# Loading x and v chunk by chunk in a two-stage conv and mixture-of-experts kernel

### Which function is being tuned?

```python
v   = ln_c(x)                                   # layer norm over channels, per pixel
mu, var = mean(v, (0, 2, 3)), var(v, (0, 2, 3)) # over all images: needs all of v first
xn  = (v - mu) * rsqrt(var + 1e-4) * gamma + beta_bn
y   = conv3x3(sign(xn), sign(W)) + b
m   = box3x3(mean(abs(xn), channels))
x1  = x + relu(y * m * alpha)                   # alpha = mean(abs(W)) per output channel
t   = ln(x1)                                    # tokens of 64 channels, one per pixel
out = x1 + t + sum over the two best of 8 experts: c_e * (gelu(t @ w1[e] + b1[e]) @ w2[e] + b2[e])
```

### What does the change do?

x and v of the second stage are loaded in 7 chunks per pair instead of two parts (3 and 4 chunks), each chunk with a semaphore of its own; SyncE issues the load of x 4 slots ahead of the convolution's slot and that of v 3 slots ahead of Sign's. The first pair's v is loaded as soon as the first stage's last variance sums are done (its squares lie in the same buffer) and that chunk of pair 0 is stored; the wait for all stores now stands behind these loads.

```diff
+XLOAD, VLOAD = CONV + 4, SIGN + 3
...
-        x_a, x_b = sem("x_a"), sem("x_b")
-        v_a, v_b = sem("v_a"), sem("v_b")
+        x_in = [sem(f"x_in{k}") for k in range(NCH)]
+        v_in = [sem(f"v_in{k}") for k in range(NCH)]
...
-            def load(dst, src, p, first, done):
+            def load_x(p, k):
+                wait(sp, x1_done, 7 * (p.n - 1) + k + 1)
                 passed(sp)
-                cols = slice(0, first) if done in (x_a, v_a) else slice(first, PIX)
-                sp.dma_start(dst[:, cols], src[p.n, :, cols]).then_inc(done, 16)
+                sp.dma_start(xin[:, at(k)], x_d[p.n, :, at(k)]).then_inc(x_in[k], 16)
+
+            def load_v(p, k):
+                if p.first():
+                    return
+                wait(sp, sums_ps, 7 * (p.n - 1) + k + 1)
+                passed(sp)
+                sp.dma_start(vt[:, at(k)], v_d[p.n, :, at(k)]).then_inc(v_in[k], 16)
...
+            sp.wait_ge(p_var, 2 * NP)
+            for k in range(NCH):
+                sp.wait_ge(v_stored[k], 16)
+                passed(sp)
+                sp.dma_start(vt[:, at(k)], v_d[0, :, at(k)]).then_inc(v_in[k], 16)
             for k in range(NCH):
                 sp.wait_ge(v_stored[k], 16 * NP)
...
-                    p = tau + 2
-                    if j == 1 and p.live():
-                        wait(sp, x1_done, 7 * (p.n - 1) + HA)
-                        load(xin, x_d, p, HA * CH, x_a)
-                    if j == 4 and p.live():
-                        wait(sp, x1_done, 7 * (p.n - 1) + NCH)
-                        load(xin, x_d, p, HA * CH, x_b)
-                    p = tau + 3
-                    if j == 0 and p.live() and not p.first():
-                        wait(sp, sums_ps, 7 * (p.n - 1) + NCH)
-                        load(vt, v_d, p, VA * CH, v_b)
-                    p = tau + 4
-                    if j == 4 and p.live() and not p.first():
-                        wait(sp, sums_ps, 7 * (p.n - 1) + VA)
-                        load(vt, v_d, p, VA * CH, v_a)
+                    on(tau, j, XLOAD, load_x)
+                    on(tau, j, VLOAD, load_v)
                     on(tau, j, DONE, store)
                     on(tau, j, SIGN, shift)
...
-            load(vt, v_d, Pair(0, 0), VA * CH, v_a)
-            load(vt, v_d, Pair(0, 0), VA * CH, v_b)
             steps(sp, step)
...
             def sign(p, k):
-                if k == 0:
-                    act.wait_ge(v_a, 16 * p.n + 16)
-                if k == VA:
-                    act.wait_ge(v_b, 16 * p.n + 16)
+                act.wait_ge(v_in[k], 16 * p.n + 16)
...
             def add_x(p, k):
-                if k == 0:
-                    pool.wait_ge(x_a, 16 * (p.n + 1))
-                if k == HA:
-                    pool.wait_ge(x_b, 16 * (p.n + 1))
+                pool.wait_ge(x_in[k], 16 * (p.n + 1))
```

### Where does the old version spend its time?

The page is one execution under the profiler, slowest core; times in us unless marked ns, Lnnn a source line. Parts: engine busy times, 40 slices in busy tenths (PEclk is TensorE's granted clock), DMA queues, the critical chain, the costliest instruction groups (busy, mean ns, idle before and its releaser), DMA issues.

```text
span 1752.6 us, 44184 instructions
## 1 busy us (share of the span) xinstructions
PE 1665.3 (95%) x10257; PEld 640.2 (37%) x10257; DVE 1375.5 (78%) x4983; ACT 1140.8 (65%) x2111; POOL 687.9 (39%) x2180
## 2 busy tenths in 40 slices
PE   6999949799999999999999999999999999999998
PEld 2333313233333333333333333333333333333332
DVE  3888842788888887888878887888788888888886
ACT  4666636567676766666767666767666667656554
POOL 2444402644444443444434443444344444444310
PEclk8999957899999999999999999999999999999999
DMA  5888645322222222122222222222222221110000
GB/s 161 250 257 256 228 150 164 92 91 60 89 60 79 70 70 78 55 85 66 82 66 81 70 81 67 81 71 81 67 82 69 81 71 59 39 43 17 22 23 27
DMA packets 98724, 159.56 MB, mean 91 GB/s; under 512 B 17808, under 2 KB 89984, under 8 KB 98464
## 3 DMA queue, kind: packets, MB, share of 16 engines
q1 hardware_dynamic: 97440, 155.83, 28.6%
q10 hardware_dynamic: 1024, 0.85, 0.2%
HBM read 78.64 MB, written 51.38 MB: 74 GB/s over the span
## 4 chain that ended last, share of the span: by engine, by line
PE 78%; issue 8%; POOL 5%; DVE 5%; ACT 2%; SPq 1%; POOLq 1%; DVEq 0%; DMA 0%; ACTq 0%
PE bank L718 23%; PE bank L743 19%; PE bank L648 7%; PE bank L491 7%; PE bank L729 5%; PE bank L685 5%; PE bank L506 4%; PE bank L498 4%; PE bank L740 2%; POOL rtz L1343 1%; POOL rtz L1344 1%; PE bank L704 1%; POOL rtz L1342 1%; POOL prt L1345 1%; ACT hid L904 1%
## 5 line engine op out<-in xcount | busy, mean ns | idle before, releaser
L1180 DVE TENSOR_TENSOR hs<-bank,hid 128x448 f32<-128x448 f32 x896 | 552.6, 618 | 205.6 <-ACT hid L904 203.0
L904 ACT ACTIVATE hid<-bank,b1s 128x448 f32<-128x448 f32 x896 | 519.5, 631 | 280.1 <-PE bank L718 279.9
L718 PE MATMUL bank<-u,w1s 64*128 64x448 f32 x1792 | 459.0, 589 | 9.5 <-issue 5.0
L743 PE MATMUL bank<-hs,w2s 128*64 128x448 f32 x1792 | 426.6, 552 | 0.8 <-DVE hs L1180 0.8
L1342 POOL TENSOR_TENSOR rtz<-rt 112x8 f32<-112x8 f32 x336 | 67.8, 202 | 424.7 <-DVE rt L1161 406.6
L718 PEld LDWEIGHTS bank<-u,w1s 64*128 64x128 f32 x1792 | 135.1, 185 | 222.0 <-ACT hid L904 161.1
L1398 POOL TENSOR_TENSOR x1t<-x1t,u 128x448 f32<-128x448 f32 x112 | 133.6, 1193 | 174.2 <-DVE u L1170 174.2
L743 PEld LDWEIGHTS bank<-hs,w2s 128*64 128x64 f32 x1792 | 112.3, 136 | 154.6 <-issue 126.5
L729 PE MATMUL bank<-ct,spread 64*128 64x448 bf16 x896 | 160.1, 350 | 7.2 <-DVE hs L1180 6.2
L860 ACT ACTIVATE yr<-bank,par 128x448 f32<-128x448 f32 x112 | 81.1, 724 | 115.5 <-PE bank L648 115.4
L491 PE MATMUL bank<-vt,img_mean 128*32 128x448 f32 x448 | 146.2, 579 | 6.6 <-ACT vt L853 5.1
(11 more groups left out here) (131 smaller groups left out, 2597.7 us busy)
## 6 DMA issues: line engine op xcount, KB each, us to landing
xs<-sg SPq DMA_DIRECT2D x448, 58.0 KB, 2.0
v_scratch<-x1t SPq DMA_DIRECT2D x112, 224.0 KB, 2.9
out_dram<-ob SPq DMA_DIRECT2D x112, 224.0 KB, 2.0
vt<-v_scratch SPq DMA_DIRECT2D x16, 896.0 KB, 5.6
xin<-in_x_dram SPq DMA_DIRECT2D x16, 896.0 KB, 4.7
xin<-in_x_dram SPq DMA_DIRECT2D x56, 224.0 KB, 3.7
xs<-in_x_dram SPq DMA_DIRECT2D x56, 224.0 KB, 3.4
vt<-v_scratch SPq DMA_DIRECT2D x16, 672.0 KB, 4.4
```

The lines of the kernel that those rows point to most:

```text
L718: pe.matmul(z_b[i][:, :CH], w1s[rows, m * 128:(m + 1) * 128], u[rows, k, :], start=True, stop=True).then_inc(z_ps, 1)
L743: mm = pe.matmul(rows[i], w2s[:, m, :], hs[:, 2 * (m % 2) + i, :], start=False, stop=(m == EP - 1))
L904: nc.scalar.activation(hid[:, 2 * (m % 2) + i, :], z_b[i][:, :CH], ACT.Gelu, bias=b1s[:, m:m + 1]).then_inc(h_done, 1)
L1180: nc.vector.tensor_tensor(hs[:, h, :], cb_b[i][:, :CH], hid[:, h, :], ALU.mult).then_inc(s_done, 1)
```

### What were the times without the change?

| what | value |
|---|---|
| time, median of 3 runs | 1749.91 us (1748.8 to 1751.51) |
| the profiled execution: its time, its span | 1754.4 us, 1752.6 us |
| granted TensorE clock, mean | 0.975 |
| PE busy | 1665.3 us, 95% |
| VectorE (DVE) busy | 1375.5 us, 78% |
| ScalarE (ACT) busy | 1140.8 us, 65% |
| GpSimd (POOL) busy | 687.9 us, 39% |

### Faster or slower?

About level: a run takes 0.16% less time than it did.

The changed kernel took 1746.61 us (median of 20 runs, 1744.47 to 1749.97) beside 1749.66 us (20 runs, 1746.85 to 1753.78) for the kernel before: ratio 0.9984, 95% interval [0.9977, 0.9991].

A forecast was written before the change was run, and what follows sets the result against it. The prediction took PE as the second stage's bottleneck, with the loads off the path. It summed 1749.9 - 0.5 + 1 to about 1750.4 and predicted 1750.2 us, range 1745.5 to 1754.5, no measurable change.

The forecast's parts named there:

- The step on the seam: Seam between the two stages: loading the first v earlier gains nothing, as Sign waits for the batch statistics; term 0.
- SyncE's load issues: SyncE's queue in the filling: 14 load issues per pair in place of 4 cost 0 to 1 us.
- The 0.5 us hoped for from Sign's waits for the shifts: Second stage: smaller transfers may take 0.5 us off the 1.2 us that Sign waits for shifts into xs.
- The step that failed: Rest of the second stage: PE is the bottleneck and the loads lie off the path; loading earlier gains 0.
- The faster case that the forecast named: Filling: smaller transfers let TensorE run without gaps that drop its clock; some 5 us back, about 1745; chance of faster 0.18.

### Why was the prediction wrong?

The main cause of the measured gain, 2.8 us (ratio 0.9984 [0.9977, 0.9991]): the second stage's middle is a hardware loop over two pairs, and at each of its four jumps back TensorE (PE in the profile), GpSimd and ScalarE stand still 1.1 to 2.2 us and VectorE longest. In the kernel before, VectorE, the last to jump, did so about 1.3 us after the issue of a 672 KB load of v, and stood 19.0 us in four waits; with x and v in 224 KB chunks it stood 11.9 us. TensorE in turn waited 5.0 us in four until VectorE had read the bank that it overwrites next, and 0.4 us after the change. Moving only that load one slot later in the old kernel, every transfer as large as before, brought VectorE's waits to 9.1 us and the time to 0.9969 [0.9957, 0.9981] of the old.

The measured 1746.61 us lies inside the forecast range of 1745.5 to 1754.5. That is luck: the range was made for other terms, and the place where the gain arose stood in the sum at nothing. (The sum itself came to 1750.4 and the forecast said 1750.2; nothing hangs on that.)

- The step on the seam, where the first stage ends and the second begins, was right. The forecast said that the earlier first load of v gains nothing because the first Sign waits for the batch statistics. It waited 14.28 us for them after the change and 14.27 before, and with the load put back behind all stores the changed kernel still kept its gain (0.9975 [0.9966, 0.9984]).
- SyncE's load issues were right in kind: 14 per pair in place of 4 were to cost 0 to 1 us in the filling. Signs still came every 3.15 us there. From the first Sign to the first finished chunk the traces show 113.94 us before (356.86 - 242.92) and 112.86 after (354.33 - 241.47), and 113.8 to 114.4 in four variants of the two kernels; no loss is seen. The 112.86 is 0.9 us under all the others, but with the same chunked loads in the filling and only the first load of v put back behind all stores it was 113.96. So a gain there is not shown; what made the one execution shorter stays open.
- The 0.5 us hoped for from Sign's waits for the shifts, the copies of its output, did not come: 1.2 us before, 1.8 after.
- The step that failed: in the rest of the second stage the forecast said that "the loads lie off the path. Term: 0 from loading earlier". It was read from who waits for v and x: no engine does. But a load can hold up an engine that never asks for its data. The row was in the trace: VectorE idle for 19.0 us in four waits put down to "issue" (nothing that the profile shows held it), about 181 us apart, in a stage in which PE, at 95% busy over the span, seemed to set the pace. At those four places it did not: the chunk took 16.0 to 16.8 us, where chunks away from the jumps take 12.4 on average, and TensorE's idle time between 500 and 1600 us fell from 21.3 us to 17.0 with the change.
- The faster case that the forecast named, TensorE's clock no longer dropping in the filling, is not what happened: the granted clock rose from 0.84 to 0.91 between 300 and 320 us and fell from 0.84 to 0.74 in the next 20 us. The 5 us put on that case came from no row.

That the wait is instruction fetching is borne out by the DMA rows: in 1.9 us after VectorE's stop the old kernel's queues began 102 data packets and no instruction packet; with the load moved away they began four instruction packets and no data, and VectorE was running again 2.22 us after its stop. Over all four jumps the first instruction packet after the stop began 1.84 to 2.01 us later in the old kernel, 0.24 to 1.13 in the changed one and 0.24 to 0.48 with the load moved, for waits of 19.0, 11.9 and 9.1 us. The trace does not say which engine an instruction packet belongs to, so that link is inferred; the dependence on the load in flight is shown. The Trainium skill, "Runtime: NRT & Kernel Launch", section "Instruction fetch mechanics", says that a taken branch whose target lies outside the small window of instructions on chip forces a fetch by DMA before the engine goes on. By that rule, the trace agrees: even with no load near, VectorE's four waits came to 9.1 us and ScalarE's to 8.8.

How much of VectorE's wait reaches the end is less sure. Between the profiled executions the four jumps gave 5.9 us, and the medians differ by 3.05 us; the profiled execution of the old kernel was 4.7 us slower than its median. The old kernel with x alone in chunks is the better measure: it kept the old time (ratio 1.0003), its profiled execution was 1 us faster than its median, and against it the four faster kernels gain 3.6 to 5.5 us at the jumps; by the ratios of the medians they gain 2.8 to 6.3. In that kernel TensorE's wait for VectorE to read the bank came to only 1.2 us, though it was no faster than the old one, so that row shows the path and not the whole cost. How the waits at the jumps spread over the unprofiled runs was not measured. Nor was it tried what a chunk of x costs VectorE by itself. In the changed kernel a chunk of x was issued 0.8 to 1.0 us and one of v up to 0.3 us before VectorE's stop. With v alone in chunks, the one issued 3.3 to 3.4 us before, the kernel took 1744.91 us; the changed kernel with the first v behind all stores, on the same chip, took 1747.75; VectorE's waits were 9.1 and 13.2 us.

### What carries over to other kernels?

Where a kernel has a hardware loop, look at the jumps back in the trace: idle time put down to "issue" once per turn is what the jump costs an engine. Here a large load issued shortly before the last engine's jump made it longer, and that reached the end. The remedy need not be smaller transfers; issuing that load one slot later was worth at least as much here (ratio 0.9969 against 0.9984). And that no engine waits for a load's data does not put the load off the path.

### What did the runs show of the hardware that was not expected?

- A jump back cost VectorE 2.1 to 2.5 us in the kernel whose load had been moved away from it, and 3.9 to 5.1 us in the two kernels in which a 672 KB load had been issued 1.3 to 1.4 us before; ScalarE's waits at the same jumps stayed at 8.6 to 9.3 us for four in all six kernels.
- A smaller load did the same to another engine. In the two kernels in which a 224 KB chunk was issued 1.5 to 1.8 us before GpSimd's stop, GpSimd's four waits came to 9.9 and 10.2 us, in the other four to 7.3 to 7.7. One of the two, with v alone in chunks, had the lowest time of all (1744.91 us, ratio 0.9964), so nothing of this wait shows at the end.
- On SyncE's queue, 14 load issues per pair in place of 4 cost the pipeline nothing that shows, even where a chunk lasts 3.15 us and four shifts take 2.38 us of it.
